# Graph attention on eight cores: the rectifier in one ScalarE pass, two normalisations on GpSimd, a second turned tile copied by VectorE

## The chip, the cores and the metric

The kernel runs as one program on the 8 NeuronCores of a Trainium2 chip. A core has five engines with queues of their own: TensorE (PE, its weight loads apart as PEld), VectorE (DVE), ScalarE (ACT), GpSimd (POOL) and SyncE (SP, which issues DMAs here). They meet only at semaphores. The metric is the device time in microseconds of the slowest core. The cores don't talk to each other: all of them compute attention and the Mamba layer for all batches, and each finishes 64 of the 512 nodes.

## What is computed

`x` is 16 batches of 512 nodes by 128 features, `adj` a 512 x 512 mask. The stage at hand is the first one; each residual step normalises its input.

```python
def _layernorm(x, axis=-1, eps=1e-05):
    m = jnp.mean(x, axis=axis, keepdims=True)
    v = jnp.var(x, axis=axis, keepdims=True)
    return (x - m) / jnp.sqrt(v + eps)
...
Wh = jnp.einsum('bnf,fo->bno', h, W)
a1, a2 = (a[:Fout, 0], a[Fout:, 0])
s1 = Wh @ a1
s2 = Wh @ a2
e = s1[:, :, None] + s2[:, None, :]
e = jnp.where(e >= 0, e, ALPHA * e)
e = jnp.where(adj_matrix[None] == 0, -jnp.inf, e)
attention = jax.nn.softmax(e, axis=-1)
h_prime = jnp.einsum('bij,bjo->bio', attention, Wh)
```

The result is added to x. That sum, normalised again, feeds a Mamba layer, an ODE layer on the graph and a mixture of experts, which the change does not touch.

## The kernel before

`setup` loads and prepares weights and statistics, `attention` is the stage of the change, and `mamba`, `own_ode` and `experts` follow. Each is a block with a barrier around it. Inside, every engine has its own program written out by hand, and its instructions run in that order; nothing is scheduled by a planner.

A batch has 512 nodes, so T = 4 tiles of 128. The loops on all engines run over b, and work of several batches is under way at once. For one batch the chain is this:

- `norm` (L428, VectorE): h = (X - mean) * rstd, four instructions of 128x128 into `gat_h`. TensorE turns them (L571, bank `gat_b_turn`), ScalarE copies them to `gat_ht` (`keep_ht`, L666).
- `project`: TensorE makes s2 spread over all partitions (L578) and Wh with two more columns, s1 and 0.8 * s1 (L583). Half of Wh is copied by VectorE (L434), half by ScalarE (L693).
- `mask` (L442, VectorE): four times s2 plus minus infinity off the graph, 128x512 into `gat_masked`, with the row maximum in `gat_top`. s2 is scaled by LEAK = 0.2 already.
- `leaky` (L673, ScalarE): a Relu of 4 times that plus 0.8 * s1, into `gat_leaky`; `score` (L395, GpSimd) adds it to `gat_masked`. With a constant taken into the exponent's bias the sum is the leaky rectifier.
- `tops` (L453, L456, L459, VectorE): three steps on 128x4 for that bias. `exp` (L682, ScalarE) makes probabilities and their sum.
- `turn` (L591, TensorE): each tile of probabilities is turned into a bank `gat_b_pt`, and copied to `gat_probs_t` by `evacuate`: tile 1 by VectorE (L465), tiles 0, 2 and 3 by ScalarE (L688). `mix` (L600) multiplies it with Wh.
- `update` (L471, L476, VectorE) divides by the sum and adds to X. `stats`, `means`, `keep` (L495, L501, L96, L97) make mean and variance, copy them to `mean_var` and add epsilon; GpSimd takes the power (L104, about 1 us).
- `norm2` (L515, VectorE) makes h2, TensorE turns it (`transposes2`, L612), ScalarE copies it (L698), four small matmuls give dt (L618), and VectorE adds a bias (`keep_dt`, L520). `add_bias` (L401, GpSimd) adds a vector to X.

Two things go beside it. `x_stats` (VectorE, L483 to L489) and `x_rstd` (GpSimd, L390) prepare the statistics of later batches while b is 1 to 10. In batches 4, 5, 7, 8, 10 and 11 TensorE also computes a part of the powers that the ODE layer needs (`own_rows`, L628), which waits for `keep_dt`, since both use `gat_b_turn`, and which stands ahead of the batch's first mix.

In iteration b TensorE does: turn tiles 0 and 1, dt of b-3, own rows, mix 0, turn 2, mix 1, turn h of b+3, turn 3, mix 2, project b+3, turn h2 of b-2, mix 3. VectorE before does: copy tile 1, dt of b-3, Wh and masks of b+2, update b-1, tops b+2, x_stats b+5, norm2 b-2, stats b-1, norm b+4, means and keep b-1.

## Time and profile before

| | us |
|---|---|
| median of 3 runs | 731.88 (730.93 to 732.35) |
| profiled execution | 731.19 |
| its span on the slowest core (core 3) | 729.4 |
| spans of the other cores | 721.2 to 728.2 |

The span runs from the first to the last instruction; 1.8 us lie around it. Stages on core 3: setup to about 25 us, attention to about 243, then Mamba to about 567, the ODE layer and the experts. Busy time is work that an engine has in hand, waiting for a shared port included. In a timeline row the first number is the start, the second the duration of the merged instructions, and the bracket the idle time before with what ended it. A group's "mean ns" is of one instruction; consecutive ones on VectorE and ScalarE overlap by some 0.08 us. PEclk is the granted clock as a share of full speed.

### The profile page before, as it was taken

The numbers are of one execution on the slowest core, as the hardware profiler recorded it, in microseconds if no ns is written. First come the engines' busy times: TensorE is split into PE (matmuls) and PEld (weight loads), VectorE is DVE, ScalarE is ACT, GpSimd is POOL, SyncE is SP. The second block draws the span as 40 slices with busy tenths as digits, with TensorE's granted clock in tenths as the row PEclk, the third lists the DMA queues.
The fourth block names the chain that finished last, engine by engine and source line by source line (L and its number), as shares of the span: only waits on it lengthen the run. The fifth ranks groups of instructions, "written<-read, shape, count | busy, mean of one in ns | idle before, by whom it ended". The sixth has DMA issues, their size and how long they took to land. (4 is left out here: it accounts for less than half of the span.)

```text
span 729.4 us, 13886 instructions; the slowest of 8 cores (721.2 to 729.4 us)
## 1 busy us (share of the span) xinstructions
PE 631.5 (87%) x3959; PEld 543.3 (74%) x3959; DVE 595.5 (82%) x1642; ACT 460.1 (63%) x944; POOL 457.8 (63%) x561
## 2 busy tenths in 40 slices
PE   3678898898978678999999999999996979996885
PEld 3457797888977567888888888888895467895563
DVE  5588989999976667899999999999975676724995
ACT  0268656665863577888888888888872223314662
POOL 3356656674763227888888888888898362401543
PEclk9989879998978679999999999999999789998996
DMA  7720000000000000000000000000000000000000
GB/s 187 190 61 2 1 2 1 1 1 1 2 1 1 8 19 9 10 11 10 11 10 11 10 10 11 10 11 10 10 9 1 0 1 0 2 0 1 1 1 29
DMA packets 21291, 12.25 MB, mean 17 GB/s; under 512 B 5048, under 2 KB 19360, under 8 KB 21216
## 3 DMA queue, kind: packets, MB, share of 16 engines
q1 hardware_dynamic: 19584, 11.10, 6.0%
q8 instruction: 33, 0.54, 0.3%
q10 hardware_dynamic: 1632, 0.27, 0.2%
q14 instruction: 42, 0.34, 0.2%
HBM read 8.47 MB, written 0.79 MB: 13 GB/s over the span
## 5 line engine op out<-in xcount | busy, mean ns | idle before, releaser
L395 POOL TENSOR_TENSOR gat_masked<-gat_masked,gat_leaky 128x512 f32<-128x512 f32 x64 | 81.2, 1270 | 70.9 <-ACT gat_leaky L673 70.6
L1254 DVE SCALAR_TENSOR_TENSOR mb_conv<-mb_b_proj,conv_w,mb_conv 128x511 f32<-128x511 f32 (+1 forms) x141 | 104.2, 743 | 6.5 <-ACT mb_conv L1047 3.9
L600 PE MATMUL gat_b_o<-gat_wh,gat_probs_t 128*128 128x128 f32 x512 | 77.7, 300 | 3.6 <-DVE gat_probs_t L465 1.8
L600 PEld LDWEIGHTS gat_b_o<-gat_wh,gat_probs_t 128*128 128x128 f32 x512 | 70.5, 213 | 6.1 <-ACT gat_probs_t L688 3.3
L1206 POOL TENSOR_TENSOR mb_y_gated<-mb_y,mb_z 128x256 f32<-128x256 f32 x64 | 51.7, 808 | 33.5 <-DVE mb_y L1304 33.5
L941 PEld LDWEIGHTS mb_b_y<-mb_xdt,mb_seg_exp 128*128 128x128 f32 x512 | 67.3, 192 | 3.4
L941 PE MATMUL mb_b_y<-mb_xdt,mb_seg_exp 128*128 128x64 f32 x512 | 64.0, 268 | 0.0
L1266 DVE TENSOR_TENSOR mb_seg_exp<-mb_seg_exp,mb_xh 128x512 f32<-128x512 f32 x64 | 55.8, 872 | 5.1 <-ACT mb_seg_exp L1080 5.1
L1187 POOL TENSOR_TENSOR mb_xdt<-mb_xh,dt 128x256 f32<-128x256 f32 x64 | 40.5, 633 | 22.2 <-ACT mb_xh L1092 16.6
L673 ACT ACTIVATE gat_leaky<-gat_masked,gat_wh 128x512 f32<-128x512 f32 x64 | 45.5, 716 | 6.5 <-DVE gat_top L442 6.5
L1080 ACT ACTIVATE mb_seg_exp<-mb_b_seg 128x512 f32<-128x512 f32 x64 | 38.3, 599 | 16.6 <-PE mb_b_seg L906 15.9
L1854 POOL TENSOR_TENSOR ex_hw<-ex_r,router_wide 128x512 f32<-128x512 f32 x16 | 25.5, 1597 | 36.0 <-ACT ex_r L1966 22.2
L1189 POOL TENSOR_TENSOR mb_xd<-mb_xh,d_wide 128x256 f32<-128x256 f32 x64 | 48.0, 749 | 0.0
L682 ACT ACTIVATE gat_probs<-gat_masked,gat_exp_bias 128x512 f32<-128x512 f32 x64 | 45.7, 718 | 0.0
L1188 POOL TENSOR_TENSOR mb_xw<-mb_xh,dt_decay_out 128x256 f32<-128x256 f32 x64 | 45.2, 707 | 0.0
L956 PE MATMUL mb_b_yt<-mamba_w_out_lin,mb_yt 128*128 128x128 f32 x256 | 42.9, 291 | 2.6 <-ACT mb_yt L1097 2.6
L1769 ACT ACTIVATE ode_z_turned<-ode_b_z 128x512 f32<-128x512 f32 x16 | 9.6, 598 | 55.0 <-PE ode_b_z L91 55.0
L442 DVE CUSTOM_DVE_ANT_0 gat_masked<-gat_b_s,neg_mask 128x512 f32<-128x512 f32 x64 | 40.2, 681 | 2.4 <-PE gat_b_s L578 2.3
L591 PE MATMUL gat_b_pt<-ident,gat_probs 128*128 128x128 f32 x256 | 41.2, 301 | 0.0
L1097 ACT ACTIVATE mb_yt<-mb_b_yt 128x256 f32<-128x256 f32 x64 | 24.2, 377 | 25.0 <-PE mb_b_yt L950 25.0
L1213 POOL TENSOR_TENSOR mb_rms<-mb_rms,minus_half 128x1 f32<-128x1 f32 x64 | 38.1, 595 | 2.5 <-ACT mb_square L1106 2.3
L956 PEld LDWEIGHTS mb_b_yt<-mamba_w_out_lin,mb_yt 128*128 128x128 f32 x256 | 35.6, 196 | 5.0 <-ACT mb_yt L1097 3.7
(334 smaller groups left out, 2023.7 us busy)
## 6 DMA issues: line engine op xcount, KB each, us to landing
X<-in_x SPq DMA_DIRECT2D x16, 256.0 KB, 6.2
mb_ct<-mb_xbc SPq DMA_DIRECT2D x16, 128.0 KB, 2.2
seg_rows_in<-cum_rows SPq DMA_DIRECT2D x128, 2.0 KB
adj<-in_adj SPq DMA_DIRECT2D x4, 256.0 KB, 4.8
w<-in_L_ffn_W SPq DMA_DIRECT2D x2, 512.0 KB
seg_rows_in<-cum_rows SPq DMA_DIRECT2D x64, 4.0 KB
w<-in_L_ffn_Wo SPq DMA_DIRECT2D x1, 512.0 KB
out<-ex_out SPq DMA_DIRECT2D x2, 256.0 KB, 2.3
```

What stands on the lines that cost most here:

```text
L395: pool.tensor_tensor(z, z, V[:, t, :], ALU.add).then_inc(S("scored"), 1)
L591: mm = pe.transpose(b_pt[t % 2][:, s * P:(s + 1) * P], PS[b % 2][:, t, s * P:(s + 1) * P], m.IDENT[:, :])
L600: mm = pe.matmul(b_o[u][:, t * P:(t + 1) * P], PT[t % 2][:, s, :], WH[b % RING][:, s, 0:128], start=(s == 0), stop=(s == T - 1))
L673: act.activation(V[:, t, :], ZM[u][:, t, :], ACT.Relu, bias=WH[b % RING][:, t, 129:130], scale=(1 - LEAK) / LEAK)\
L682: act.activation(PS[u][:, t, :], ZM[u][:, t, :], ACT.Exp, bias=BIAS[u][:, 2, t:t + 1], accum_out=SUM[b % RING][:, t:t + 1]).then_inc(S("ex ...
L941: mm = pe.matmul(bank[:, HD * h:HD * h + HD], ES[q % 4][:, h, :], XDT[q % 2][:, HD * h:HD * h + HD], start=True, stop=True)
L956: mm = pe.matmul(b_yt[:, 256:384], YT[q % 2][:, g, :], m.WF[:, g, :], start=(g == 0), stop=(g == 1))
L1188: pool.tensor_tensor(heads(XW[k][:, :]), xh, over_heads(m.DD, q), ALU.mult).then_inc(S("x_scaled"), 1)
L1189: pool.tensor_tensor(heads(XD[q % 3][:, :]), xh, m.DH[:, :].unsqueeze(2).broadcast_to([P, HEADS, HD]), ALU.mult).then_inc(S("x_scaled"), 1)
L1206: pool.tensor_tensor(YG[q % 2][:, 0:INNER], Y[q % 2][:, :], ZS[b % 2][:, c, :], ALU.mult).then_inc(S("y_ready"), 1)
L1254: op = dve.scalar_tensor_tensor(out=dst, in0=bank_of(b, k)[:, 0:N - back], scalar=m.CW[:, g, 3 - back:4 - back], in1=dst, op0=ALU.mult, op ...
L1266: dve.tensor_tensor(es, es, XH[q % 3][:, 320:448].unsqueeze(1).broadcast_to([P, HEADS, P]), ALU.mult).then_inc(S("m_ready"), 1)
```

## The change

Both normalisations go to GpSimd (as an addition of the negated mean, in the new tile `minus_mean`, and a multiplication). The rectifier becomes one Prelu on ScalarE with alpha 0.2, so `score`, the scaled second column of Wh and one of the three steps of `tops` go. VectorE copies tiles 1 and 3. `bn_aggr` writes into `mean_var` directly.

```diff
@@ -388,11 +387,15 @@
                     at = slice(b * T, (b + 1) * T)
                     pool.wait_ge(S("x_stats_kept"), b - m.FIRST + 1)
                     pool.tensor_tensor(m.RSTD[:, at], m.RSTD[:, at], m.MHALF[:, 0:T], ALU.pow).then_inc(S("x_rstd"), 1)
-
-                def score(b, t):
-                    z = ZM[b % 2][:, t, :]
-                    pool.wait_ge(S("leaky_made"), b * T + t + 1)
-                    pool.tensor_tensor(z, z, V[:, t, :], ALU.add).then_inc(S("scored"), 1)
+                    pool.tensor_scalar(m.NMEAN[:, at], m.MV[:, at, 0], -1.0, None, ALU.mult).then_inc(S("x_rstd"), 1)
+
+                def norm(b):
+                    wait(pool, S("h_turned"), b - 1)
+                    wait(pool, S("x_rstd"), 2 * (b - m.FIRST + 1))
+                    for t in range(T):
+                        q = b * T + t
+                        pool.tensor_scalar(H[b % 2][:, t, :], m.X[:, q * P:(q + 1) * P], m.NMEAN[:, q:q + 1],
+                                           m.RSTD[:, q:q + 1], ALU.add, ALU.mult).then_inc(S("h_ready"), 1)
...
-                for b in range(2):
+                def norm2(b):
+                    at = slice(b * T, (b + 1) * T)
+                    pool.tensor_scalar(m.NMEAN[:, at], m.MV[:, at, 0], -1.0, None, ALU.mult).then_inc(S("rstd1"), 1)
+                    pool.wait_ge(S("rstd1"), 2 * (b + 1))
+                    if b < B - 1:
+                        wait(pool, S("h2_turned"), b)
+                    else:
+                        pool.wait_ge(S("h_turned"), B)
...
+                for b in range(5):
+                    norm(b)
                 for b in range(B + 2):
                     if 2 <= b:
                         make_rstd(pool, m, S("stats1_kept"), b - 2).then_inc(S("rstd1"), 1)
-                    if b + 2 < B:
-                        score(b + 2, 0)
-                        score(b + 2, 1)
-                        score(b + 2, 2)
+                        norm2(b - 2)
+                    if 1 <= b and b + 4 < B:
+                        norm(b + 4)
+                    if m.FIRST <= b + 5 < B:
+                        x_rstd(b + 5)
                     if 2 <= b:
                         add_bias(b - 2)
-                    if b + 2 < B:
-                        score(b + 2, 3)
-                    if m.FIRST <= b + 5 < B:
-                        x_rstd(b + 5)
...
                     for t in ts:
-                        wait(dve, S("exped"), (b - 2) * T + t + 1)
+                        wait(dve, S("leaky_made"), (b - 2) * T + t + 1)
                         dve.tensor_tensor_reduce(ZM[u][:, t, :], b_s2[:, :], m.NEGM[:, t, :], 1.0, 3 * NEG, ALU.add,
                                                  ALU.max, TOP[u][:, t:t + 1]).then_inc(S("masked"), 1)
...
+                    s1, c, bias = WH[b % RING][:, :, 128], BIAS[u][:, 0, :], BIAS[u][:, 1, :]
+                    dve.scalar_tensor_tensor(out=c, in0=TOP[u][:, :], scalar=-1.0, in1=s1,
                                              op0=ALU.mult, op1=ALU.subtract).then_inc(S("tops"), 1)
-                    dve.wait_ge(S("tops"), 3 * b + 1)
-                    dve.scalar_tensor_tensor(out=low, in0=c, scalar=LEAK, in1=c, op0=ALU.mult, op1=ALU.min)\
-                       .then_inc(S("tops"), 1)
-                    dve.wait_ge(S("tops"), 3 * b + 2)
-                    dve.scalar_tensor_tensor(out=bias, in0=s1, scalar=LEAK, in1=low, op0=ALU.mult, op1=ALU.add)\
+                    dve.wait_ge(S("tops"), 2 * b + 1)
+                    dve.scalar_tensor_tensor(out=bias, in0=c, scalar=LEAK, in1=c, op0=ALU.mult, op1=ALU.min)\
                        .then_inc(S("tops"), 1)
...
-                    wait(dve, S("stats1_kept"), b)
+                    wait(dve, S("x_rstd"), 2 * (b - m.FIRST + 1))
                     for t in range(T):
-                        dve.bn_aggr(MVS[:, t, :], ST[:, t, :]).then_inc(S("stats1_known"), 1)
+                        dve.bn_aggr(m.MV[:, b * T + t, :], ST[:, t, :]).then_inc(S("stats1_known"), 1)
 
                 def keep(b):
                     dve.wait_ge(S("stats1_known"), b * T + T)
-                    keep_stats(dve, m, MVS, b, S("stats1_kept"))
...
+                    at = slice(b * T, (b + 1) * T)
+                    dve.tensor_scalar(m.RSTD[:, at], m.MV[:, at, 1], LN_EPS, None, ALU.add).then_inc(S("stats1_kept"), 1)
 
...
                         keep_wh(b + 2)
-                        mask(b + 2, range(T))
+                        mask(b + 2, range(3))
+                    if b < B:
+                        evacuate(b, 3)
+                    if b + 2 < B:
+                        mask(b + 2, range(3, T))
...
                         x_stats(b + 5)
-                    if 2 <= b <= B + 1:
-                        norm2(b - 2)
                     if 1 <= b < B:
                         stats(b - 1)
-                    if 1 <= b and b + 4 < B:
-                        norm(b + 4)
                     if 1 <= b < B:
...
-                    wait(act, S("scored"), (b - 1) * T + t + 1)
-                    act.activation(V[:, t, :], ZM[u][:, t, :], ACT.Relu, bias=WH[b % RING][:, t, 129:130], scale=(1 - LEAK) / LEAK)\
+                    wait(act, S("exped"), (b - 1) * T + t + 1)
+                    act.activation(V[:, t, :], ZM[u][:, t, :], ACT.Prelu, bias=WH[b % RING][:, t, 128:129], alpha=LEAK)\
                        .then_inc(S("leaky_made"), 1)
...
+                    act.wait_ge(S("leaky_made"), b * T + t + 1)
+                    act.wait_ge(S("tops"), 2 * b + 2)
                     wait(act, S("recip"), b - RING + 1)
                     wait(act, S("probs_turned"), (b - 2) * T + t + 1)
-                    act.activation(PS[u][:, t, :], ZM[u][:, t, :], ACT.Exp, bias=BIAS[u][:, 2, t:t + 1],
+                    act.activation(PS[u][:, t, :], V[:, t, :], ACT.Exp, bias=BIAS[u][:, 1, t:t + 1],
                                    accum_out=SUM[b % RING][:, t:t + 1]).then_inc(S("exped"), 1)
 
...
@@ -734,8 +720,6 @@
                         leaky(b + 2, 1)
                     if b + 1 < B:
                         exp(b + 1, 2)
-                    if b < B:
-                        evacuate(b, 3)
                     if b + 2 < B:
                         leaky(b + 2, 2)
                     if 2 <= b <= B + 1:
```

On GpSimd one batch of the loop, in the middle of the stage, was this before (`gat_masked` and `gat_leaky` are the masked scores and their rectified part):

```order
L390 TENSOR_TENSOR rstd<-rstd,minus_half 128x4 [waits x_stats_kept]
L104 TENSOR_TENSOR rstd<-rstd,minus_half 128x4 [waits stats1_kept]
L395 TENSOR_TENSOR gat_masked<-gat_masked,gat_leaky 128x512 [waits leaky_made] x3
L401 TENSOR_TENSOR X<-X,b_lin_wide 128x512 [waits h2_ready]
L395 TENSOR_TENSOR gat_masked<-gat_masked,gat_leaky 128x512 [waits leaky_made]
```

and is this now (`mamba_h` is h2, `gat_h` the first normalisation of a later batch):

```order
L104 TENSOR_TENSOR rstd<-rstd,minus_half 128x4 [waits stats1_kept]
L408 TENSOR_SCALAR minus_mean<-mean_var 128x4
L416 TENSOR_SCALAR mamba_h<-X,minus_mean,rstd 128x128 [waits h2_turned,rstd1]
L416 TENSOR_SCALAR mamba_h<-X,minus_mean,rstd 128x128 x3
L397 TENSOR_SCALAR gat_h<-X,minus_mean,rstd 128x128 [waits x_rstd,h_turned]
L397 TENSOR_SCALAR gat_h<-X,minus_mean,rstd 128x128 x3
L389 TENSOR_TENSOR rstd<-rstd,minus_half 128x4 [waits x_stats_kept]
L390 TENSOR_SCALAR minus_mean<-mean_var 128x4
L404 TENSOR_TENSOR X<-X,b_lin_wide 128x512 [waits h2_ready]
```

The four additions of 128x512 are gone, and eight instructions of 128x128 and two small ones stand in their place; `x_rstd` now comes ahead of the bias, and both powers are followed by a negation.

On VectorE the piece from the input's statistics to the last small step of a batch was this before:

```order
L489 TENSOR_SCALAR rstd<-mean_var 128x4 [waits x_stats_known]
L515 TENSOR_SCALAR mamba_h<-X,mean_var,rstd 128x128 [waits h2_turned,rstd1]
L515 TENSOR_SCALAR mamba_h<-X,mean_var,rstd 128x128 x3
L495 BN_STATS gat_stats<-X 128x6 [waits stats1_known,x1]
L495 BN_STATS gat_stats<-X 128x6 x3
L428 TENSOR_SCALAR gat_h<-X,mean_var,rstd 128x128 [waits x_rstd,h_turned]
L428 TENSOR_SCALAR gat_h<-X,mean_var,rstd 128x128 x3
L501 BN_AGGR gat_mean_var<-gat_stats 128x2 [waits stats1_kept,stats1]
L501 BN_AGGR gat_mean_var<-gat_stats 128x2 x3
L96 TENSOR_SCALAR mean_var<-gat_mean_var 128x8 [waits stats1_known]
L97 TENSOR_SCALAR rstd<-gat_mean_var 128x4
```

and is this now:

```order
L489 TENSOR_SCALAR rstd<-mean_var 128x4 [waits x_stats_known]
L495 BN_STATS gat_stats<-X 128x6 [waits stats1_known,x1]
L495 BN_STATS gat_stats<-X 128x6 x3
L501 BN_AGGR mean_var<-gat_stats 128x2 [waits stats1]
L501 BN_AGGR mean_var<-gat_stats 128x2 x3
L506 TENSOR_SCALAR rstd<-mean_var 128x4 [waits stats1_known]
```

Both normalisations and the copy of 128x8 are gone from between the statistics.

Also on VectorE, where the masks of batch b+2 stand (ISA is the masking instruction, `gat_b_pt` the bank with a turned tile of probabilities), there is now:

```order
L445 ISA gat_masked,gat_top<-gat_b_s,neg_mask 128x512 [waits leaky_made]
L445 ISA gat_top 128x1
L465 COPY gat_probs_t<-gat_b_pt 128x512 [waits mixed,probs_turned]
L445 ISA gat_masked,gat_top<-gat_b_s,neg_mask 128x512 [waits leaky_made,s2_ready]
L445 ISA gat_top 128x1
L471 RECIPROCAL gat_recip<-gat_sum 128x4 [waits x1,exped]
```

The copy (L465) waits for TensorE's turn of the fourth tile of batch b; before, the four masks followed each other and the update came right behind.

## Rows read from the trace of the kernel before

**Rows 1.** The page, first line and section 1 (busy time, share, instructions).

```profile
span 729.4 us, 13886 instructions; the slowest of 8 cores (721.2 to 729.4 us)
...
PE 631.5 (87%) x3959; PEld 543.3 (74%) x3959; DVE 595.5 (82%) x1642; ACT 460.1 (63%) x944; POOL 457.8 (63%) x561
```

**Rows 2.** Time windows: length, busy time by engine, PEclk, DMA share, GB/s.

```profile
45.40:88.90 43.50, 37.49 (x267) 32.83 (x266) 39.33 (x142) 33.01 (x74) 28.11 (x24) 0.93 0.01 4
88.90:193.10 104.20, 95.52 (x690) 89.64 (x690) 97.57 (x363) 67.77 (x151) 64.83 (x56) 0.89 0.01 1
193.10:231.50 38.40, 34.49 (x256) 32.98 (x255) 29.20 (x116) 24.54 (x54) 22.47 (x20) 0.87 0.00 1
```

**Rows 3.** Groups of VectorE from 88.9 to 193.1 us: busy us, mean ns, idle before.

```profile
L442 DVE CUSTOM_DVE_ANT_0 gat_masked<-gat_b_s,neg_mask 128x512 f32<-128x512 f32 x32 | 20.1, 680 | 0.1
L428 DVE TENSOR_SCALAR gat_h<-X,mean_var,rstd 128x128 f32<-128x128 f32 x36 | 19.5, 602 | 0.0
L515 DVE TENSOR_SCALAR mamba_h<-X,mean_var,rstd 128x128 f32<-128x128 f32 x32 | 9.8, 369 | 0.0
...
L96 DVE TENSOR_SCALAR mean_var<-gat_mean_var 128x8 f32<-128x8 f32 x8 | 6.8, 852 | 0.3
...
L465 DVE COPY gat_probs_t<-gat_b_pt 128x512 f32<-128x512 f32 x8 | 5.5, 682 | 4.7 <-PE gat_b_pt L591 4.7
L453 DVE SCALAR_TENSOR_TENSOR gat_exp_bias<-gat_top,gat_wh 128x4 f32<-128x4 f32 x8 | 4.3, 537 | 0.0
...
L459 DVE SCALAR_TENSOR_TENSOR gat_exp_bias<-gat_wh,gat_exp_bias 128x4 f32<-128x4 f32 x8 | 1.3, 162 | 0.3
```

**Rows 4.** Groups of GpSimd over the whole span, shapes kept apart.

```profile
L395 POOL TENSOR_TENSOR gat_masked<-gat_masked,gat_leaky 128x512 f32<-128x512 f32 x64 | 81.2, 1270 | 70.9 <-ACT gat_leaky L673 70.6
...
L104 POOL TENSOR_TENSOR rstd<-rstd,minus_half 128x4 f32<-128x4 f32 x31 | 31.3, 1010 | 2.6 <-DVE rstd L1326 1.7 <-DVE rstd L97 0.9
...
L1444 POOL TENSOR_SCALAR ode_h<-X,mean_var,rstd 128x128 f32<-128x128 f32 x16 | 19.5, 1219 | 23.2 <-DVE ode_hs_low L1516 22.4 <-ACT ode_hs_high L1756 0.9
...
L220 POOL TENSOR_SCALAR below_r<-mask_gt 128x128 fp32r<-128x128 f32 x1 | 0.6, 557 | 0.1
...
L225 POOL TENSOR_SCALAR rstd<-mean_var 128x8 f32<-128x8 f32 x3 | 0.7, 241 | 10.6 <-DVE mean_var L314 10.5
```

**Rows 5.** Line L1444 by itself: durations min/median/max.

```profile
L1444 POOL TENSOR_SCALAR ode_h<-X,mean_var,rstd x16: 793/851/3623, 568.7 to 631.3; 128x128 f32<-128x128 f32 x16
```

**Rows 6.** Timeline of GpSimd: four additions, then two normalisations back to back.

```profile
34.26 4.94 POOL L395 TENSOR_TENSOR gat_masked<-gat_masked,gat_leaky 128x512 f32<-128x512 f32 x4 [12.46 <-ACT gat_leaky L673]
...
588.98 1.59 POOL L1444 TENSOR_SCALAR ode_h<-X,mean_var,rstd 128x128 f32<-128x128 f32 x2
```

**Rows 7.** Timeline of VectorE, lines L428: alone, then beside four additions.

```profile
25.68 2.13 DVE L428 TENSOR_SCALAR gat_h<-X,mean_var,rstd 128x128 f32<-128x128 f32 x8
...
34.20 5.08 DVE L428 TENSOR_SCALAR gat_h<-X,mean_var,rstd 128x128 f32<-128x128 f32 x4
```

**Rows 8.** Timeline of TensorE: own rows of batches 4 and 5, up to the last turn.

```profile
92.58 3.67 PE L628 MATMUL gat_b_turn<-own_rows_turned,L 128*128 128x64 f32 x16 [0.27 <-DVE dt_raw L520]
...
100.12 0.60 PE L591 MATMUL gat_b_pt<-ident,gat_probs 128*128 128x128 f32 x4
...
106.63 2.00 PE L628 MATMUL gat_b_turn<-own_rows_turned,L 128*128 128x64 f32 x16 [0.27 <-DVE dt_raw L520]
108.46 1.11 PE L600 MATMUL gat_b_o<-gat_wh,gat_probs_t 128*128 128x128 f32 x8
...
111.17 0.60 PE L591 MATMUL gat_b_pt<-ident,gat_probs 128*128 128x128 f32 x4
```

**Rows 9.** The page, section 5: the two costly groups of ScalarE.

```profile
L673 ACT ACTIVATE gat_leaky<-gat_masked,gat_wh 128x512 f32<-128x512 f32 x64 | 45.5, 716 | 6.5 <-DVE gat_top L442 6.5
...
L682 ACT ACTIVATE gat_probs<-gat_masked,gat_exp_bias 128x512 f32<-128x512 f32 x64 | 45.7, 718 | 0.0
```

**Rows 10.** Waits from 25 to 232 us: total, times, longest.

```profile
PE gat_b_turn L612 <- DVE mamba_h L515: 10.7, 7, 2.8
```

More of the change, by code:

```diff
@@ L344, in attention @@
         HTS = [mem.sb(f"gat_ht{u}", P, N) for u in range(2)]
-        WH = [mem.sb(f"gat_wh{k}", P, T, 130) for k in range(RING)]
+        WH = [mem.sb(f"gat_wh{k}", P, T, 129) for k in range(RING)]
         ZM = [mem.sb(f"gat_masked{u}", P, T, N) for u in range(2)]
@@ L350, in attention @@
         TOP = [mem.sb(f"gat_top{u}", P, T) for u in range(2)]
-        BIAS = [mem.sb(f"gat_exp_bias{u}", P, 3, T) for u in range(2)]
+        BIAS = [mem.sb(f"gat_exp_bias{u}", P, 2, T) for u in range(2)]
         SUM = [mem.sb(f"gat_sum{k}", P, T) for k in range(RING)]
@@ L464, in evacuate @@
                     wait(dve, S("mixed"), b * T + t - 1)
-                    dve.tensor_copy(PT[t % 2][:, :, :], tiles(b_pt[t % 2][:, :])).then_inc(S("probs_t1"), 1)
+                    dve.tensor_copy(PT[t % 2][:, :, :], tiles(b_pt[t % 2][:, :])).then_inc(S(f"probs_t{t % 2}"), 1)
                 def update(b):
@@ L524, in _ @@
                                 m.DTB[:, :].unsqueeze(1).broadcast_to([P, T, HEADS]))
-                norm(0)
-                norm(1)
                 for b in range(2):
@@ L530, in _ @@
                     tops(b)
-                    norm(b + 2)
-                norm(4)
                 for b in range(B + 3):
```

42 lines of the change are left out of this document (11 added, 31 removed).

## The prediction, made before the changed kernel was run

> **What bounds the kernel now.** The page gives TensorE 87% and VectorE 82% of the span [rows 1], which are averages over four stages. The change touches one of them, the attention stage (about 25 to 243 us). The time windows read it in three stretches [rows 2]: batches 0 to 3 (43.5 us), batches 4 to 11 (104.2 us), batches 12 to 15 (38.4 us). In the middle one VectorE is busy 97.57 of 104.2 us, so it is the engine that never rests, at 13.0 us a batch. TensorE is busy 95.52 us there, but at a granted clock of 0.89, and it waits for VectorE's second normalisation: in the whole stage seven waits of 10.7 us [rows 10]. ScalarE (67.77) and GpSimd (64.83) have room. In the last stretch the roles turn: VectorE 29.20 of 38.4 us, TensorE 34.49 at a clock of 0.87. So VectorE sets the pace up to batch 11, and TensorE, delayed by VectorE's h2 tiles and by the lower clock that follows such waits, sets it after.
>
> **What leaves VectorE.** From the groups of the middle stretch, eight batches [rows 3]: first normalisation 19.5 us, second 9.8, copying the statistics 6.8, third step of the bias 1.3. Together 37.4 us, or 4.7 a batch. The durations hold more than arithmetic. Eight L428 alone take 2.13 us, four beside GpSimd's additions take 5.08, and those additions take 4.94 over the same time [rows 6, 7]: each VectorE instruction let one of GpSimd's pass. So part of what leaves is waiting (mean 602 ns against 2.13/8 = 266).
>
> **What is added to VectorE.** One more copy of turned tiles a batch: 682 ns a piece [rows 3], 5.5 us for eight. Busy time becomes 97.57 - 37.4 + 5.5 = 65.7 us, or 8.2 a batch; with 0.4 for the semaphore steps between dependent small instructions, 8.6. Copying two instead of one column fewer, and writing the aggregate straight into mean_var, cost nothing more.
>
> **Small waits that stay.** Four little VectorE instructions a batch can still be held by GpSimd: the two bias steps, and the two that prepare rstd. The first bias step takes 537 ns where its sister with the same number of elements takes 162 [rows 3], so such a hold is 0.38 us today. With GpSimd nearly always busy each of the four could wait between 0 and a whole instruction of 0.8. I take 0.4 each, half an instruction, which is what L453 shows: 1.6 in all, of which 0.5 is already in the 8.2. That makes 8.6 + 1.1 = **9.7 us a batch for VectorE**.
>
> The Trainium skill, "SBUF — State Buffer", § Who interferes with whom, says that VectorE and GpSimd share one pair of SBUF ports, held for a whole instruction, and that the one that comes second blocks fully; "Perfetto Trace Analysis", § Optimizing Scalar/DVE Operations, concludes that moving work between the two might not help. By that rule the outcome is rival D below; the pair of timelines [rows 6, 7] agrees with it for long runs on both sides.
>
> **GpSimd.** Its four additions of 1.27 leave (5.1 a batch, [rows 4]). The middle stretch held 64.83 us of its work, 8.1 a batch, so 3.0 stay, and 3.3 in a batch that has both powers of 1.01 and the bias (one more pass over 128x512, 1.27 like the additions). Added: eight normalisations and two small negations of 0.24 (L225). The price of a normalisation is the term I am least sure of, since no GpSimd instruction of before adds and then multiplies. Nearest is L1444, subtract and multiply on the same shape: 793 smallest, 851 median [rows 5], two in 1.59 undisturbed [rows 6]. Below lies L220, one operation on the same shape, 557; above, L1444's mean of 1219 under VectorE's traffic [rows 4]. I take 0.80, because the nearest shape and kind at its undisturbed pace fits a stage where VectorE's remaining instructions seldom hold the ports. So 3.3 + 0.5 + 8 x 0.80 = 10.2, with hand-overs **10.3 us a batch for GpSimd**, above VectorE's 9.7. The change makes GpSimd the slowest in ordinary batches.
>
> "GPSIMD Engine Reference", § 3.1, in the Trainium skill, gives 1.8 cycles an element at 1.2 GHz for its best one-input loop. As an estimate from that page 128 elements are 0.19 us beyond the fixed part of 0.24, or 0.43 a normalisation; the sum would then end near 704. No row here shows a pace like it.
>
> **ScalarE.** Prelu takes the place of Relu with the same shape and a bias from a column: 716 ns, where Exp takes 718 [rows 9]. I take 716; nothing in the rows puts a different function of one pass elsewhere. The order of instructions has as many table loads in both programs. One tile copy a batch leaves. The wait for GpSimd's addition between rectifier and exponent disappears. ScalarE has 36 us free in the middle stretch, so none of this is on the path.
>
> **The new wait on VectorE.** The copy of the fourth turned tile stands behind three masks. Behind it are the fourth mask, update, bias and statistics, and TensorE's last mix. In a plain batch TensorE needs a mix, four transposes of h and the turn after VectorE's first copy. From 108.46 to 111.17 it does two mixes and two groups of four transposes in 2.71 us [rows 8]; half of that, the turn of 0.44 and a hand-over are 2.0. VectorE spends 1.8 on three masks (680 ns each less the overlap, [rows 3]) and some 0.4 on what stands ahead of them: just hidden. In the six batches with own rows (4, 5, 7, 8, 10, 11) TensorE first computes those, which wait for VectorE's dt. From their start to the start of the last turn was 4.54 us at full clock (106.63 to 111.17) and that turn 0.44 more, so 5.0 [rows 8]. VectorE's batch is then copy 0.6, dt and hand-over 0.4, these 5.0, a hand-over 0.1, and what follows the copy: 9.7 less the 2.9 ahead of it, 6.8. Sum 12.9, and **13.0 us** with a few slow-clock matmuls; 11.4 for batch 11, whose input statistics are no longer made.
>
> **The sum.** Stage start: the first normalisation on GpSimd is 4 x 0.80 = 3.2 where VectorE took 1.06, so all up to the second turn comes 2.1 later. The third one needs that turn, at about 34.8, and ends at 38.1, where VectorE's crawled to 39.3 (34.20 + 5.08, [rows 7]): 1.2 earlier, of which I keep 0.7 for what else is late: -0.7. Batches 0 to 3: a first of 8.5 and three of 10.3 are 39.4 against 43.5: -4.1. Batches 4 to 11: 5 x 13.0 + 11.4 + 2 x 10.4 = 97.2 against 104.2: -7.0. Batches 12 to 15: GpSimd's norm ahead of its bias is early enough, since its batch there is 1.0 + 0.2 + 3.2 + 1.3 = 5.7, so TensorE's waits and their slow clock go; 34.49 busy at 0.87 is 30.0 at full clock, and with a remainder of waits 31 against 38.4: -7.4. Stage end: the last second normalisation stands on GpSimd behind that of batch 14 and its bias, 3.2 instead of 1.1 for each and partly hidden: +1.0. Together -18.2. The later stages are as before. The profiled execution took 731.19 (span 729.4), the median of the runs is 731.88, 0.7 apart; I apply the difference to the median: **714 us**, 2.5% faster.
>
> **Rivals.**
> A. *Normalisations at the cheap end.* At L220's 0.56 GpSimd needs 8.3 a batch and VectorE is the bound with some 9.3: five plain batches give 5 more, start and end 3: 706.
> B. *GpSimd becomes the bound everywhere.* At L1444's mean of 1.22 it needs 3.8 + 9.8 = 13.6 a batch, more than today's 13.0. Against the forecast that is three early batches x 3.3, five own x 0.6, two plain x 3.2, one of 1.0, and 5 at start and end: +25, **739, slower**. It decides from about 1.1 a normalisation. For it speaks that L1444 has that mean, with one record of 3.6 [rows 5]; against it, the median of 0.85 and that VectorE's longest instructions with two SBUF inputs or none in PSUM leave this stage.
> C. *The fourth tile's wait at half clock.* In batch 4 the same path of TensorE took 92.58 to 100.12 instead of 4.54 [rows 8], 3.0 longer. Six times that is 18: 732, no change. TensorE waits some 1.5 us ahead of each own product, which favours a drop; in batch 5 it stayed at full clock.
> D. *The shared ports take the gain back.* If each of the four small instructions waits out a whole one of GpSimd's, that is 3.2 a batch instead of 1.6, and ten batches give back 16 us: 730. For it speaks L453's 537 against 162 while GpSimd was busy only 62% of the time; against it, that the mean wait behind a shorter instruction is shorter.
>
> **How the numbers follow.** Forecast 714 (say 708 to 721) 0.52; A 0.22; B 0.09; C 0.10; D 0.07. About 0.2% is what a measurement of this kernel can tell from no change. Faster by more than that: 0.52 + 0.22 + two thirds of D and a third of C = 0.82; same 0.07; slower 0.11. The range of 8 in 10 goes from 700, A with no slow clock in own batches, to 730, C or long holds.
>
> **What would show it.** Right: GpSimd's normalisations near 0.80 and GpSimd 95% busy in batches 1 to 3; VectorE near 8.5 busy a batch, idle ahead of the copy of the fourth tile in the six own batches; TensorE's waits for h2 tiles gone up to the stage end; mixing batches 12 to 15 in some 31 us. Wrong: normalisations off 0.8, a wait on h or h2 tiles in TensorE's rows, ScalarE above 716 on the rectifier, or a clock under 0.85 in the middle stretch.

## The result, and where the time went

The changed kernel takes **711.86 us** (median of four runs, 709.52 to 715.4) against 731.54 for the kernel before, a ratio of 0.9734 with a 95% interval of 0.969 to 0.9779: 2.7% faster. The forecast was 714, in a range from 700 to 730. The total is close, but the reasons behind it are only partly those of the prediction, and the experiments found a version that gains nearly twice as much.

The page of the changed kernel: first line, section 1 and the clock of section 2.

```profile
span 711.2 us, 13827 instructions; the slowest of 8 cores (702.0 to 711.2 us)
...
PE 618.1 (87%) x3959; PEld 531.3 (75%) x3959; DVE 533.7 (75%) x1497; ACT 454.9 (64%) x928; POOL 439.6 (62%) x654
...
PEclk9999999999995999999999999999995889998897
```

Against [rows 1] VectorE lost 61.8 us of busy time and GpSimd 18.2. Now the three stretches of the attention stage (batches 0 to 3, 4 to 11, 12 to 15), as time windows of the changed kernel on its slowest core, beside [rows 2]:

```profile
39.75:81.40 41.65, 35.23 (x267) 31.87 (x266) 28.27 (x117) 33.17 (x72) 15.30 (x30) 0.96 0.02 6
81.40:177.50 96.10, 89.50 (x691) 83.68 (x689) 66.27 (x294) 65.56 (x143) 58.14 (x106) 0.95 0.01 2
177.50:208.70 31.20, 29.80 (x258) 28.82 (x257) 21.06 (x83) 22.72 (x50) 16.73 (x28) 1.00 0.00 1
```

The stretches shrank by 1.9, 8.1 and 7.2 us, and the first begins 5.7 us earlier. The point to read is the middle row: in 96.1 us TensorE is busy 89.5 (clock 0.95, before 0.89), VectorE 66.3 and GpSimd 58.1. Neither of the two engines whose load the prediction added up sets the pace. TensorE does, with one short wait in every batch that is read below. Averaged over the eight cores, the last mix of the stage ends at 206.8 us instead of 227.4, 20.6 earlier; the stage's last step on VectorE (`keep_dt`) ends 19.9 earlier, and the difference of the medians is 19.7. So all of it comes from this stage.

The groups of VectorE and GpSimd in the middle stretch of the changed kernel (busy us, mean ns, idle before) beside [rows 3] and [rows 4]:

```profile
L465 DVE COPY gat_probs_t<-gat_b_pt 128x512 f32<-128x512 f32 x16 | 11.1, 692 | 27.3 <-PE gat_b_pt L577 27.3
...
L506 DVE TENSOR_SCALAR rstd<-mean_var 128x4 f32<-128x4 f32 x9 | 1.5, 170 | 0.3
...
L459 DVE SCALAR_TENSOR_TENSOR gat_exp_bias<-gat_exp_bias 128x4 f32<-128x4 f32 x8 | 1.3, 163 | 0.3
L456 DVE SCALAR_TENSOR_TENSOR gat_exp_bias<-gat_top,gat_wh 128x4 f32<-128x4 f32 x8 | 1.2, 154 | 0.0
```

```profile
L416 POOL TENSOR_SCALAR mamba_h<-X,minus_mean,rstd 128x128 f32<-128x128 f32 x32 | 13.9, 448 | 0.8
L397 POOL TENSOR_SCALAR gat_h<-X,minus_mean,rstd 128x128 f32<-128x128 f32 x32 | 13.9, 448 | 0.0
L404 POOL TENSOR_TENSOR X<-X,b_lin_wide 128x512 f32<-128x512 f32 x9 | 11.4, 1268 | 0.0
...
L389 POOL TENSOR_TENSOR rstd<-rstd,minus_half 128x4 f32<-128x4 f32 x8 | 8.2, 1030 | 36.3 <-DVE rstd L489 36.3
```

VectorE now idles 27.3 us in front of its copies of turned tiles, waiting for TensorE, and its small instructions take 154 to 171 ns where the first bias step took 537 and the copy of the statistics 852. A normalisation on GpSimd is 448 ns, and GpSimd idles 36.3 us waiting for VectorE's statistics.

One plain batch (6) and the head of one with own rows (7) on TensorE (start us, us, idle before in brackets):

```profile
107.09 1.16 PE L586 MATMUL gat_b_o<-gat_wh,gat_probs_t 128*128 128x128 f32 x8
...
109.85 0.60 PE L577 MATMUL gat_b_pt<-ident,gat_probs 128*128 128x128 f32 x4
110.28 1.06 PE L586 MATMUL gat_b_o<-gat_wh,gat_probs_t 128*128 128x128 f32 x8
111.93 1.10 PE L564 MATMUL gat_b_s<-gat_ht,gat_wa_wide 128*128 128x512 f32 x2 [0.59 <-DVE gat_top L445]
...
115.08 1.04 PE L577 MATMUL gat_b_pt<-ident,gat_probs 128*128 128x128 f32 x8
...
117.18 2.04 PE L614 MATMUL gat_b_turn<-own_rows_turned,L 128*128 128x64 f32 x16 [0.27 <-DVE dt_raw L510]
119.02 2.03 PE L586 MATMUL gat_b_o<-gat_wh,gat_probs_t 128*128 128x128 f32 x8
```

And what VectorE does there:

```profile
110.49 0.69 DVE L465 COPY gat_probs_t<-gat_b_pt 128x512 f32<-128x512 f32 x1 [1.18 <-PE gat_b_pt L577]
111.09 0.68 DVE L445 CUSTOM_DVE_ANT_0 gat_masked<-gat_b_s,neg_mask 128x512 f32<-128x512 f32 x1
...
124.00 0.69 DVE L465 COPY gat_probs_t<-gat_b_pt 128x512 f32<-128x512 f32 x1 [4.72 <-PE gat_b_pt L577]
```

TensorE has just finished the fourth turn (109.85 to 110.45) and the third mix when it wants to project batch 9's h (L564). That needs the bank of s2, and the bank is free only once VectorE has made the fourth mask of batch 8. The mask stands behind the copy of the fourth tile, and the copy behind the turn that TensorE has only just done. Every batch up to 13 goes through this loop; the list of TensorE's waits sums what shows as idle:

```profile
PE gat_b_s L564 <- DVE gat_top L445: 9.0, 14, 1.4
```

From one turn of tile 0 to the next (105.11 to 115.08) a plain batch takes 9.97 us. Those with own rows take 11.88, or 13.5 when TensorE falls to half clock behind the own products (the eight matmuls at 119.02 take 2.03 us, others 1.06 to 1.16).

### The profile page after: what moved, and what is told of

The parts are those of the page before. It is cut to its first block and busy times, and to the rows that moved or that the text cites. A ratio compares the mean times of both kernels' runs of the same rounds, so it can differ in the third digit from the quotient of the medians.

```text
span 711.2 us, 13827 instructions; the slowest of 8 cores (702.0 to 711.2 us)
## 1 busy us (share of the span) xinstructions
PE 618.1 (87%) x3959; PEld 531.3 (75%) x3959; DVE 533.7 (75%) x1497; ACT 454.9 (64%) x928; POOL 439.6 (62%) x654
## 5 line engine op out<-in xcount | busy, mean ns | idle before, releaser
L586 PE MATMUL gat_b_o<-gat_wh,gat_probs_t 128*128 128x128 f32 x512 | 73.9, 290 | 5.2 <-ACT gat_probs_t L674 5.0
L1190 POOL TENSOR_TENSOR mb_y_gated<-mb_y,mb_z 128x256 f32<-128x256 f32 x64 | 51.7, 808 | 33.7 <-DVE mb_y L1288 32.7
L586 PEld LDWEIGHTS gat_b_o<-gat_wh,gat_probs_t 128*128 128x128 f32 x512 | 67.0, 204 | 6.5 <-ACT gat_probs_t L674 6.4
L925 PEld LDWEIGHTS mb_b_y<-mb_xdt,mb_seg_exp 128*128 128x128 f32 x512 | 69.0, 196 | 3.6
L925 PE MATMUL mb_b_y<-mb_xdt,mb_seg_exp 128*128 128x64 f32 x512 | 65.7, 272 | 0.0
L465 DVE COPY gat_probs_t<-gat_b_pt 128x512 f32<-128x512 f32 x32 | 22.1, 692 | 51.0 <-PE gat_b_pt L577 51.0
L1838 POOL TENSOR_TENSOR ex_hw<-ex_r,router_wide 128x512 f32<-128x512 f32 x16 | 25.4, 1587 | 36.5 <-ACT ex_r L1950 22.4
L668 ACT ACTIVATE gat_probs<-gat_leaky,gat_exp_bias 128x512 f32<-128x512 f32 x64 | 45.5, 715 | 0.0
L104 POOL TENSOR_TENSOR rstd<-rstd,minus_half 128x4 f32<-128x4 f32 x31 | 31.8, 1024 | 20.7 <-DVE rstd L506 18.6
L389 POOL TENSOR_TENSOR rstd<-rstd,minus_half 128x4 f32<-128x4 f32 x10 | 10.3, 1030 | 50.6 <-DVE rstd L489 50.6
```

What stands on the lines that cost most here:

```text
L586: mm = pe.matmul(b_o[u][:, t * P:(t + 1) * P], PT[t % 2][:, s, :], WH[b % RING][:, s, 0:128], start=(s == 0), stop=(s == T - 1))
L668: act.activation(PS[u][:, t, :], V[:, t, :], ACT.Exp, bias=BIAS[u][:, 1, t:t + 1], accum_out=SUM[b % RING][:, t:t + 1]).then_inc(S("exped" ...
L925: mm = pe.matmul(bank[:, HD * h:HD * h + HD], ES[q % 4][:, h, :], XDT[q % 2][:, HD * h:HD * h + HD], start=True, stop=True)
L1190: pool.tensor_tensor(YG[q % 2][:, 0:INNER], Y[q % 2][:, :], ZS[b % 2][:, c, :], ALU.mult).then_inc(S("y_ready"), 1)
```

## The experiments

They ran in three sets, each beside the kernel before on the same chip (medians there 733.24, 731.96 and 730.82), so ratios are compared. "Last mix" is where TensorE's last mix of the stage ends, mean of eight cores; "three batches" is the time from batch 6's first turn to batch 9's (one plain batch, two with own rows) on the core whose clock falls least in between. In the kernel before and with the normalisations alone it falls in batch 7 on all eight cores, so these two values hold up to 1.6 us of half clock; the others hold none. Traces are of one execution each. Up to the first turn the changed kernel, "four masks" and "fourth copy on ScalarE" have the same code, and that turn still starts at 39.7, 40.7 and 41.6 (means of eight cores), so differences of a microsecond or two in "last mix" can be scatter.

| version | median us | ratio, 95% interval | last mix | three batches |
|---|---|---|---|---|
| before | 731.54 | | 227.4 | 37.9 |
| changed kernel | 711.86 | 0.9734 (0.969 to 0.9779) | 206.8 | 33.7 |
| four masks, then the copy | 701.71 | 0.958 (0.9553 to 0.9608) | 196.3 | 31.3 |
| subtract on GpSimd | 715.49 | 0.977 (0.9735 to 0.9805) | 209.2 | 33.7 |
| rectifier alone | 704.62 | 0.9628 (0.9597 to 0.9659) | 202.7 | 32.1 |
| fourth copy on ScalarE | 698.77 | 0.9545 (0.9517 to 0.9574) | 198.0 | 31.3 |
| normalisations alone | 721.52 | 0.9855 (0.9826 to 0.9885) | 218.7 | 37.4 |
| rectifier and copy | 736.6 | 1.0065 (1.004 to 1.0089) | 232.7 | 39.2 |
| early first copy | 696.96 | 0.9512 (0.9485 to 0.9539) | 194.1 | 31.3 |
| mix between turns | 693.72 | 0.9484 (0.9464 to 0.9504) | 194.4 | 31.3 |
| the same, subtract | 697.21 | 0.9548 (0.9527 to 0.9569) | 195.6 | 31.3 |
| the same, normalisations on VectorE | 703.83 | 0.9644 (0.9615 to 0.9672) | 200.8 | 32.1 |

**Where the copy stands.** From the changed kernel, the fourth mask is moved ahead of the copy, in VectorE's loop:

```diff
-                        mask(b + 2, range(3))
+                        mask(b + 2, range(T))
                     if b < B:
                         evacuate(b, 3)
-                    if b + 2 < B:
-                        mask(b + 2, range(3, T))
```

> The changed kernel with one thing in another order on VectorE: all four masks of batch b+2 stand ahead of the copy of the fourth turned tile of batch b, not three. In the changed kernel's trace TensorE waits 14 times, 9.0 us in all, for the fourth mask ahead of the next batch's projection. Theory 1 (that wait is on the path that sets a batch, 9.97 us = 8.93 of work + 0.76 + 0.27): plain batches go to about 9.2 us, the whole to about 702 us, 10 less than 711.9. Rival (the wait covers another one, on ScalarE's copies or on VectorE's own later work): less than 3 us gained, and the wait for gat_top comes back under another name.

The ratio falls to 0.958, and TensorE's wait for the fourth mask has left the list of its waits. The period falls by 0.82 us in both kinds of batch (9.97 to 9.15, 11.88 to 11.06), and so in each of batches 1 to 12: 0.59 of idle time and 0.23 around it. The projection's group in this version (the mean was 630 ns in the changed kernel):

```profile
L562 PE MATMUL gat_b_s<-gat_ht,gat_wa_wide 128*128 128x512 f32 x18 | 9.2, 594 | 0.0
```

So the order of two neighbouring instructions costs the change 10 us, a third of what it could have brought. Giving the copy back to ScalarE takes the same loop apart in another way (diff to the changed kernel: VectorE's loop as above without `evacuate(b, 3)`, and in ScalarE's loop):

```diff
                         exp(b + 1, 2)
+                    if b < B:
+                        evacuate(b, 3)
```

> The changed kernel with the copy of the fourth turned tile back on ScalarE at its old place, so VectorE copies one of four again and its four masks stand together. ScalarE does 7.5 us of work a batch against TensorE's 9.97. Theory 1 (VectorE did not need to be relieved of anything further and the moved copy only brought waits: 51 us of VectorE waiting for turned tiles, 9 us of TensorE waiting for masks): about 702 us, like the order with masks first. Rival (ScalarE's extra 0.5 us a batch delays its copies of h and the exponents that TensorE waits for): 708 us or more.

It came to 0.9545, with the same periods. The two intervals overlap, but the median is 2.9 us lower, and five of its six times lie below all of the other version's. The traces show one place for it: from the last mix to the stage's last step it takes 9.8 us instead of 12.1, since on VectorE the update of batch 14 stands behind the copy of batch 15 (it starts 1.4 us ahead of the last mix's end instead of 4.7). So ScalarE has room for the fourth copy, and taking it off ScalarE gained nothing, even with the masks in front of it.

**What a normalisation costs on GpSimd, and whether it matters.**

```diff
-m.NMEAN[:, q:q + 1], m.RSTD[:, q:q + 1], ALU.add, ALU.mult)
+m.MV[:, q:q + 1, 0], m.RSTD[:, q:q + 1], ALU.subtract, ALU.mult)
```

> The changed kernel with both normalisations on GpSimd written as subtract and multiply with the mean itself (the operations of the ODE layer's L1444), the negated mean still made but not read. It measures the term that the prediction mis-sized: I took 0.80 us each, the changed kernel shows 0.448. Theory 1 (the pair of operations sets the price): 0.80 to 0.85 each here, GpSimd 10.2 us of work a batch, over TensorE's 9.97, so plain batches near 10.3 to 10.6, start and end 3 later, 716 to 719 us. Rival (the price in the ODE layer was the neighbours' doing): 0.45 here too and 712 us.

Groups of GpSimd with the subtraction, from 90 to 180 us:

```profile
L416 POOL TENSOR_SCALAR mamba_h<-X,mean_var,rstd 128x128 f32<-128x128 f32 x32 | 25.2, 800 | 0.8
L397 POOL TENSOR_SCALAR gat_h<-X,mean_var,rstd 128x128 f32<-128x128 f32 x32 | 25.0, 800 | 0.0
```

The prediction's 0.80 us is exactly the price of the subtraction. The same work written as an addition of the negated mean costs 0.448. Three batches take the same 33.7 us with either, so within the batches of this order the price is hidden. It shows at the stage's end, where from the last mix to the last step it takes 14.9 us instead of 12.1. The ratios (0.977, 0.9734) cannot be told apart.

**One part at a time.** The rectifier alone: the kernel before with Prelu on ScalarE, two bias steps and no additions on GpSimd; normalisations, aggregate and copies as before. Its core:

```diff
-                    act.activation(V[:, t, :], ZM[u][:, t, :], ACT.Relu, bias=WH[b % RING][:, t, 129:130], scale=(1 - LEAK) / LEAK)\
+                    act.activation(V[:, t, :], ZM[u][:, t, :], ACT.Prelu, bias=WH[b % RING][:, t, 128:129], alpha=LEAK)\
-                    if b + 2 < B:
-                        score(b + 2, 0)
-                        score(b + 2, 1)
-                        score(b + 2, 2)
```

> The kernel before with the rectifier alone changed: Prelu on ScalarE, no addition on GpSimd, two steps for the exponent's bias; both normalisations, the copy of the statistics and the one VectorE copy of turned tiles stay as before. Theory 1 (much of VectorE's load was waiting for GpSimd's additions at the shared port): L428 falls from 602 ns to about 345 a piece, L96 from 852 to under 250, L453 from 537 to under 250; VectorE's batch goes from 13.0 to about 10.9 us and the whole to 714 to 718 us, most of the full change's gain. Rival (VectorE's own work is the load, and only moving the normalisations lightens it): the whole stays above 725 us.

0.9628, or 704.6 us, below both what was expected (714 to 718) and the full change. Groups of VectorE in this version, from 82.85 to 180.33 us:

```profile
L413 DVE TENSOR_SCALAR gat_h<-X,mean_var,rstd 128x128 f32<-128x128 f32 x36 | 13.6, 438 | 0.0
L497 DVE TENSOR_SCALAR mamba_h<-X,mean_var,rstd 128x128 f32<-128x128 f32 x38 | 10.6, 344 | 0.0
...
L96 DVE TENSOR_SCALAR mean_var<-gat_mean_var 128x8 f32<-128x8 f32 x9 | 1.5, 172 | 0.3
...
L438 DVE SCALAR_TENSOR_TENSOR gat_exp_bias<-gat_top,gat_wh 128x4 f32<-128x4 f32 x9 | 1.4, 156 | 0.0
```

With the four additions gone, the copy of the statistics falls from 852 to 172 ns, the first normalisation from 602 to 438 and the first bias step from 537 to 156. The normalisation was expected at 345. Most of them do take that; those beside GpSimd's addition of the bias, which stays, take some 740 (smallest, median and largest of the 36):

```profile
L413 DVE TENSOR_SCALAR gat_h<-X,mean_var,rstd x36: 332/336/753, 82.4 to 169.4; 128x128 f32<-128x128 f32 x36
```

So VectorE's busy time falls from 12.2 us a batch [rows 2] to 88.05/9 = 9.8 with only one bias step of 0.16 taken off it (the window of nine batches follows); the full change brings it to 8.3. The chain from mask to exponent lost its pass through GpSimd too. No run separates the two, but in the kernel before TensorE's waits for the middle stretch name VectorE's dt and h2 tiles (7.7 us) and ScalarE's copies only once (0.2), which speaks for VectorE's load.

```profile
82.85:180.33 97.48, 94.52 (x764) 88.52 (x763) 88.05 (x393) 76.89 (x169) 28.80 (x28) 0.98 0.01 2
```

The normalisations alone: the kernel before with `norm` and `norm2` on GpSimd between the additions, and the rest as it was:

```diff
                     if b + 2 < B:
                         score(b + 2, 0)
+                    if 2 <= b:
+                        norm2(b - 2)
+                    if b + 2 < B:
                         score(b + 2, 1)
                         score(b + 2, 2)
+                    if 1 <= b and b + 4 < B:
+                        norm(b + 4)
```

> The kernel before with one part of the change: both normalisations on GpSimd, as add and multiply with the negated mean; rectifier, its additions on GpSimd, the copies and the separate aggregate stay. Theory 1 (the additions of the rectifier on GpSimd were what held VectorE, and they stay): VectorE loses 3.7 us of work a batch, but GpSimd goes from 8.1 to about 12 us a batch, so GpSimd and TensorE set the pace at some 12 us and the time is 722 to 732, little or nothing gained. Rival (VectorE's load is what counts, whoever shares its ports): VectorE near 9 us a batch, periods fall to TensorE's 9.2 in plain batches and 11.1 in those with own rows, 705 or less.

0.9855, or 721.5 us: the first theory, just under its range of 722 to 732. Here GpSimd is full, and TensorE waits for its h2 tiles. A window of 80 us (order of columns as in [rows 2]), one wait, and two moments of VectorE and GpSimd:

```profile
95.00:175.00 80.00, 74.47 (x551) 69.26 (x550) 56.64 (x239) 55.48 (x123) 76.81 (x109) 0.91 0.01 2
```

```profile
PE gat_b_turn L616 <- POOL mamba_h L412: 8.2, 5, 2.1
```

```profile
129.12 1.39 DVE L475 SCALAR_TENSOR_TENSOR gat_exp_bias<-gat_top,gat_wh 128x4 f32<-128x4 f32 x1
...
130.82 0.86 DVE L505 BATCH_NORM_STATS2 gat_x_stats<-X 128x6 f32<-128x128 f32 x4
```

```profile
129.23 1.26 POOL L418 TENSOR_TENSOR gat_masked<-gat_masked,gat_leaky 128x512 f32<-128x512 f32 x1
...
130.79 1.74 POOL L412 TENSOR_SCALAR mamba_h<-X,minus_mean,rstd 128x128 f32<-128x128 f32 x4
```

The bias step ends (130.51) when the addition does (130.49). The statistics beside four normalisations take their usual 0.86; so they do beside additions, as the last section shows.

The rectifier and the copy: the rectifier alone, with VectorE's three masks, copy and fourth mask as in the change.

> The kernel before with the one-pass rectifier and the copy of the fourth turned tile on VectorE between the third and the fourth mask; the normalisations stay on VectorE. Theory 1 (where the copy stands is what costs the full change its gain: the fourth mask waits for TensorE's turn, and the next projection waits for the mask): about 0.8 us a batch more than with the rectifier alone (704.6), so 714 to 718. Rival (TensorE has slack for it here): only the copy's own 0.69 us in the batches where VectorE is close, 705 to 708.

736.6 us, 0.6% slower than the kernel before, and far outside both theories: moving the copy cost 32 us where I had allowed 14. VectorE's wait in a batch with own rows, and TensorE's waits:

```profile
137.59 0.69 DVE L447 COPY gat_probs_t<-gat_b_pt 128x512 f32<-128x512 f32 x1 [4.72 <-PE gat_b_pt L577]
```

```profile
PE gat_b_turn L598 <- DVE mamba_h L497: 14.7, 12, 2.3
PE gat_b_s L564 <- DVE gat_top L427: 7.2, 13, 0.6
```

This is batch 7 on a core whose TensorE ran at half clock; at full clock the wait is 3.08. VectorE stands idle for that long and then has the normalisations (2.6 us) and the rest of its batch still in front of it, and TensorE waits for those. This is the chain that the prediction described for batches with own rows (12.9 us); with the normalisations on VectorE it exists, and such a batch lasts 13.79 at full clock. So the parts do not add up: the copy needs the normalisations gone, and even then it stands in the wrong place.

**A faster version.** From the version with the fourth copy on ScalarE, ScalarE copies the first turned tile of batch 0 ahead of the rest of batch 1's rectifiers:

```diff
                     exp(0, t)
                     leaky(1, t)
+                    if t == 1:
+                        evacuate(0, 0)
                 for b in range(B + 3):
-                    if b < B:
+                    if 1 <= b < B:
                         evacuate(b, 0)
```

> The version with the fourth copy back on ScalarE, and at the start ScalarE copies tile 0 of batch 0 after its second exponent instead of after all of batch 1's rectifiers. TensorE waited 3.4 us for this copy and then ran at half clock. Theory 1: the first mix comes about 2.5 us earlier and so does all behind it, 696. Rival: the work of batch 1 that ScalarE then does later holds the second turn, nothing gained, 698 to 699.

TensorE at the start, on one core (number 5) without the early copy, then with it:

```profile
44.51 1.32 PE L573 MATMUL gat_b_pt<-ident,gat_probs 128*128 128x128 f32 x8
49.57 2.08 PE L582 MATMUL gat_b_o<-gat_wh,gat_probs_t 128*128 128x128 f32 x8 [3.74 <-ACT gat_probs_t L670]
```

```profile
41.49 1.32 PE L573 MATMUL gat_b_pt<-ident,gat_probs 128*128 128x128 f32 x8
43.47 1.16 PE L582 MATMUL gat_b_o<-gat_wh,gat_probs_t 128*128 128x128 f32 x8 [0.67 <-ACT gat_probs_t L670]
...
49.32 2.08 PE L582 MATMUL gat_b_o<-gat_wh,gat_probs_t 128*128 128x128 f32 x8 [2.49 <-ACT gat_probs_t L670]
```

The wait shrinks from 3.7 to 0.7, but 2.5 of it come back before the second copy of ScalarE, and the half clock with them. The last mix ends 3.9 us earlier over the cores; 1.3 of that lies ahead of the first turn, which the edit does not touch, and 2.0 in the first batch (14.0 to 12.1 from turn to turn). The ratio, 0.9512 against 0.9545, is in that direction, with overlapping intervals.

In TensorE's loop the last mix of a batch then goes between the first two turns of the next:

```diff
                     if b < B:
                         turn(b, 0)
+                    if 1 <= b <= B:
+                        mix(b - 1, 3)
+                    if b < B:
                         turn(b, 1)
```

> As the version with the early first copy, and TensorE does the last mix of a batch between the first two turns of the next, so that ScalarE copies the first turned tile meanwhile. In every batch TensorE waited 0.25 us for this copy. Theory 1 (TensorE alone sets the pace): 15 x 0.25 = 3.7 us less, 692 to 693. Rival (the second turn and its copy on VectorE come later and the wait moves to the second mix): no change, 696.

The rival holds: three batches still take 31.3 us, and the last mix ends at 194.4 against 194.1. What the ratio gains (0.9484, intervals overlapping again) does not show in the traces of this stage. It is still the fastest version run, **693.72 us, 5.2% below the kernel before** and 2.5 points below the changed one. With the subtraction instead of the addition on GpSimd:

> The fastest version so far (masks together, early first copy, last mix between two turns; 693.7 us) with GpSimd's normalisations as subtract and multiply by the mean itself, 0.80 us each instead of 0.45. GpSimd then has 8 x 0.80 + 2.3 + 1.3 + 0.5, some 10.2 us in a plain batch where TensorE needs 8.9, and 11.1 in a batch with own rows. Theory 1 (GpSimd becomes the slowest engine in plain batches and TensorE waits for h and h2 tiles): 696 to 701. Rival (the slack of the batches with own rows and the tiles made ahead carry it): no change, 693 to 695.

The ratio rises to 0.9548 with an interval clear of the other. But three batches still take 31.3 us, so the expected mechanism, GpSimd slowest in plain batches, is not what happened; the last mix is 1.2 us later, which can be scatter. What the price costs lies behind it. From the last mix to the stage's last step it takes 11.7 us instead of 9.6 (means of eight cores), because the last second normalisations have nothing to hide behind; the profiled core shows TensorE waiting for the last one's tiles, which the other version does not:

```profile
PE gat_b_pt L594 <- POOL gat_h L416: 1.7, 4, 0.8
```

That is 2.1 of the 3.5 us. Last, the same order with the normalisations and the separate aggregate on VectorE:

> The kernel before with the one-pass rectifier, the early first copy and the last mix between two turns, but with the normalisations and the separate aggregate still on VectorE and the fourth copy on ScalarE. It tells what moving the normalisations is worth where the order costs nothing. Theory 1 (VectorE, at some 9.2 us a batch with the normalisations, is just late in plain batches): 698 to 702, so the move is worth 5 us or more. Rival (TensorE hides it): 693 to 696, the move is worth nothing.

0.9644 against 0.9484: here the move to GpSimd is worth 1.6%, 6.4 us of it at the last mix (three batches 32.1 instead of 31.3) and 1.8 behind it. And without the move the two reorderings give nothing over the rectifier alone (0.9628).

## Why the prediction was right, and where it was not

**What bounded the kernel before.** That VectorE did is borne out by the rectifier alone: its busy time fell from 12.2 to 9.8 us a batch and three batches from 37.9 to 32.1. That its instructions were held by GpSimd's long additions, too (602 against 438 ns for L428). The prediction set the 602 beside 266, which is the distance from one start to the next; one such instruction by itself takes 340 ns.

**VectorE's load.** The forecast of busy time in the middle stretch was 65.7 us; it is 66.3. Some of that closeness is luck, since the sum still held the first bias step at 4.3 us and it is 1.2 now. The 9.7 us a batch for its pace failed in one term: four small holds of 0.4 each. They are about 0 (154 to 171 ns). The holds came mostly from the additions that the change removes, so they went with them. The first bias step, from which I took 0.4, was held by just those. And GpSimd, at 7.3 us a batch, is mostly idle when these steps run: of the 128 first bias steps on the eight cores 22 start beside one of its normalisations, and the longest takes 0.37.

**GpSimd.** The term I was least sure of was mis-sized: 0.80 against 0.448. GpSimd is busy 58.1/8 = 7.3 us a batch, not 10.2, and never the slowest, so the step "GpSimd the slowest in ordinary batches" failed. That these batches took 9.97, near the 10.3 forecast, is luck. This was rival A's price, even below its 0.56. Rival A's time (706) did not follow, because TensorE's loop ends a plain batch at 9.97. The Trainium skill, "GPSIMD Engine Reference", § 3.1, whose 1.8 cycles an element made the estimate of 0.43, was the better guide than my nearest row for this form; for the form with the subtraction the trace has 0.80.

**The new wait on VectorE.** The idle time is there: 4.72 us ahead of the copy in batch 7, where TensorE ran at half clock for a while, and 3.08 in a batch at full clock in the version with the subtraction. The chain behind it is shorter than thought: from 110.49 to the end of the last small step at 115.97 it is 5.5 us, not 6.8. So these batches take TensorE's 11.88, not 13.0 (batch 7 above took 13.5 for its clock). In plain batches the wait was called just hidden. VectorE does idle 1.18 us there, and that would be free, but **the step that failed** is who waits behind it: I named the fourth mask among what queues behind the copy, but not TensorE's next projection, which waits for the fourth mask. That costs 0.82 us in every batch, 10 us in all, and it is the largest thing that the prediction missed.

**ScalarE.** 718 ns for Prelu against 716, as forecast, and not on the path.

**The sum.** The pieces, forecast and measured (slowest core of each profile): stage start -0.7 and -5.7; batches 0 to 3 -4.1 and -1.9; batches 4 to 11 -7.0 and -8.1; 12 to 15 -7.4 and -7.2; stage end +1.0 and +0.5. The measured ones sum to -22.4, since they compare two different cores, each the slowest of its run; over all cores the stage ends 19.9 earlier. The first two belong together. The first turned tile comes earlier, since ScalarE's exponents no longer wait for GpSimd (with the rectifier alone it comes at 40.4 instead of 45.5, over the cores). But the first batch then takes 13.5 us instead of 10.1, because TensorE waits 3.4 us for ScalarE's first copy behind batch 1's rectifiers and goes on at half clock. Together they are -7.6 where -4.8 was forecast. That the total fits (-19.7 against -18.2) is partly luck: cheaper normalisations and vanished holds, which would have brought more, were offset by the loop through the fourth mask.

**The rivals.** B (GpSimd the bound) needed 1.1 us a normalisation and is out. C (half clock behind the own products) happens: in three of six such batches on this core, at 1.64 us each instead of 3.0. Over the eight cores it is 12 of 48, and it was 31 of 48 before the change, so it became rarer with the change. D (shared ports take the gain back) is out here: the change removes most of what did the holding. The prediction took the rule behind it too widely. The Trainium skill, "SBUF — State Buffer", § Who interferes with whom, has a VectorE instruction with two SBUF inputs contend with a GpSimd instruction that reads SBUF, and one with at most one SBUF input contend only in VectorE's two-port modes. The traces agree where the inputs decide: the bias step, with two SBUF inputs, took 1.39 us beside an addition, and the statistics, with one, their usual 0.86. The normalisation and the copy of the statistics have one such input and were held (602 and 852 ns in [rows 3]); whether they ran in such a mode, no view shows.

## What to carry to other kernels

Removing a pass on one engine can be worth more than its busy time, when its instructions held another engine's: here the one-pass rectifier alone gave 3.7% and the whole four-part change 2.7%. When an instruction that waits for an engine is put into another's queue, follow everything behind it until it comes back to the engine waited for; the loop of TensorE's turn, VectorE's copy, VectorE's mask and TensorE's projection cost 0.8 us a batch and went away when two neighbouring instructions changed places. And price parts in combination as well as alone: having VectorE make the fourth copy cost 3 us with the masks in front of it, 13 with one mask behind it, and 32 with the normalisations on VectorE too. A price that is hidden within the batches can still show at the end of a stage, where nothing runs beside it.

## What the runs showed of the hardware

On GpSimd, (x + a) * b with two columns as scalars on 128x128 takes 448 ns, and (x - a) * b takes 800; the only other difference is the tile that the column a is read from.

Not every VectorE instruction is held by GpSimd. In the kernel before, beside the same kind of GpSimd addition (128x512, two SBUF inputs), VectorE's statistics (L495) take 0.86 us for four and its updates (L476, one input in PSUM) 1.12 for four, as they do with GpSimd idle. The bias step right behind (L453, 128x4, two SBUF inputs) takes 0.41 instead of 0.16 and ends at 110.93, as the addition does at 110.91:

```profile
64.05 0.86 DVE L495 BATCH_NORM_STATS2 gat_stats<-X 128x6 f32<-128x128 f32 x4
...
109.47 1.12 DVE L476 SCALAR_TENSOR_TENSOR X<-gat_b_o,gat_recip,X 128x128 f32<-128x128 f32 x4
110.52 0.41 DVE L453 SCALAR_TENSOR_TENSOR gat_exp_bias<-gat_top,gat_wh 128x4 f32<-128x4 f32 x1
```

```profile
62.83 2.59 POOL L395 TENSOR_TENSOR gat_masked<-gat_masked,gat_leaky 128x512 f32<-128x512 f32 x2 [0.53 <-ACT gat_leaky L673]
...
109.63 1.28 POOL L395 TENSOR_TENSOR gat_masked<-gat_masked,gat_leaky 128x512 f32<-128x512 f32 x1 [0.54 <-ACT gat_leaky L673]
```

GpSimd's normalisations hold such VectorE instructions too, only for less time, as they are shorter. With the normalisations alone, the copy of the statistics takes 0.38 us beside one, against 0.17 by itself, and ends at 107.86 where the normalisation ends at 107.84:

```profile
107.48 0.38 DVE L96 TENSOR_SCALAR mean_var<-gat_mean_var 128x8 f32<-128x8 f32 x1
```

```profile
107.39 0.45 POOL L412 TENSOR_SCALAR mamba_h<-X,minus_mean,rstd 128x128 f32<-128x128 f32 x1
```
